# Attention and mixture of experts on one core: the softmax weights transposed by VectorE over DRAM, Q and K carried in pairs

**Profiler page.** How to read it: one execution, slowest core, us unless ns; L and a number is a source line. 1 busy time by engine, 2 the same in 40 slices (tenths; PEclk the granted TensorE clock), 3 DMA queues, 4 the chain that set the end, 5 groups by cost and what they waited for, 6 DMA issues and landing times. The chain is left out here.

```text
span 3764.0 us, 83734 instructions
## 1 busy us (share of the span) xinstructions
PE 3652.9 (97%) x20132; PEld 3169.3 (84%) x20133; DVE 2242.0 (60%) x7065; ACT 2254.3 (60%) x9436; POOL 1103.8 (29%) x1054
## 2 busy tenths in 40 slices
PE   7999999999999997999999999999978999999999
PEld 5888888888888875888888888888867999999998
DVE  5555555555555445888888888888883333333333
ACT  6777777777777766777777777777752222222222
POOL 2222222222222211233333333333323333333343
PEclk9999999999999998999999999999998999999999
DMA  6566665665666656555555555555555545555443
GB/s 212 190 192 194 188 192 190 192 195 186 192 190 193 194 172 196 169 184 182 177 184 180 185 174 180 179 186 178 179 178 146 130 84 114 122 119 114 85 73 54
DMA packets 600210, 623.15 MB, mean 166 GB/s; under 512 B 88399, under 2 KB 395599, under 8 KB 600016
## 3 DMA queue, kind: packets, MB, share of 16 engines
q1 hardware_dynamic: 546368, 554.95, 46.6%
q0 software_dynamic: 34336, 67.28, 9.8%
q10 hardware_dynamic: 19440, 0.15, 0.3%
HBM read 336.99 MB, written 288.76 MB: 166 GB/s over the span
## 5 line engine op out<-in xcount | busy, mean ns | idle before, releaser
L1111 POOL TENSOR_TENSOR p_sb<-p_sb,rden 128x512 f32<-128x512 f32 x256 | 267.0, 1043 | 1969.3 <-DVE rden L1050 1969.3
L833 ACT ACTIVATE p_sb<-ps_s,sbias,sscale 128x128 f32<-128x128 f32 x1024 | 455.6, 455 | 255.6 <-DVE sbias L1024 255.6
L659 PE MATMUL ps_q<-slots,xT_h 128*128 128x512 f32 x1024 | 411.7, 402 | 0.1
L659 PE MATMUL ps_y<-slots 128*128 128x512 f32 x1024 | 399.1, 390 | 9.5 <-DVE slots L1029 9.5
L660 PE MATMUL ps_q<-slots,xT_h 128*128 128x512 f32 x1024 | 399.8, 390 | 0.0
L661 PE MATMUL ps_q<-slots,xT_l 128*128 128x512 f32 x1024 | 399.5, 390 | 0.0
L661 PE MATMUL ps_y<-slots 128*128 128x512 f32 x1024 | 399.4, 390 | 0.0
L660 PE MATMUL ps_y<-slots 128*128 128x512 f32 x1024 | 398.4, 389 | 0.0
L861 ACT ACTIVATE pT<-ps_pt 128x512 f32<-128x512 f32 x256 | 153.2, 598 | 401.1 <-PE ps_pt L752 401.1
L1220 POOL DMA_INDIRECT out<-yw,meta x135 | 213.1, 1578 | 478.5 <-DVE yw L1281 445.1
L920 DVE SCALAR_TENSOR_TENSOR ln_room<-x_rows,w_raw 128x512 f32<-128x512 f32 x512 | 338.7, 689 | 2.3
(11 more groups left out here) (170 smaller groups left out, 9855.3 us busy)
## 6 DMA issues: line engine op xcount, KB each, us to landing
k_moved<-k_blocks SPq DMA_DIRECT2D x256, 256.0 KB, 3.0
q_moved<-q_blocks SPq DMA_DIRECT2D x256, 256.0 KB, 2.6
kT<-k_moved SPq DMA_DIRECT2D x1024, 64.0 KB, 2.0
q_parts<-q_moved SPq DMA_DIRECT2D x1024, 64.0 KB, 2.0
slots<-w_parts SPq DMA_DIRECT2D x64, 352.0 KB, 3.8
ln_room<-in_x SPq DMA_DIRECT2D x64, 256.0 KB, 2.8
c_in<-in_ctxT SPq DMA_DIRECT2D x128, 128.0 KB, 2.9
xT_parts<-xT_h SPq DMA_DIRECT2D x64, 256.0 KB, 2.1
```

What stands on the lines that cost most here:

```text
L659: pe.matmul(out_, a_h, b_h, start=start and i == 0, stop=False)
L833: ins = nc.scalar.activation(p_sb[:, c], ps_s[:, c], ACT.Exp, bias=sbias[:, h:h + 1], scale=sscale[:, n % 2, h:h + 1], accum_out=den[:, h: ...
L1111: nc.gpsimd.tensor_tensor(heads4(p_sb[:, :]), heads4(p_sb[:, :]), over_heads(rden[:, :]), ALU.mult).then_inc(p_scaled, 1)
```

**Timings so far.**

- time, median of 3 runs: 3766.46 us (3763.88 to 3768.12)
- the profiled execution's own time, and its span: 3765.74 us, 3764.0 us
- TensorE busy: 3652.9 us (97%)
- VectorE busy: 2242.0 us (60%)
- ScalarE busy: 2254.3 us (60%)
- GpSimd busy: 1103.8 us (29%)
- DMA, mean over the span: 166 GB/s
- VectorE in 400 to 1000 us (first pass): 305.72 us of 600
- VectorE in 1520 to 2000 us (second pass): 406.44 us of 480

**Task.**

```python
def attention(h, ctx):                    # h = layernorm(x)
    q, k, v = heads(h @ Wq), heads(ctx @ Wk), heads(ctx @ Wv)
    q, k = rmsnorm(q, gq), rmsnorm(k, gk)
    attn = softmax(einsum("bqhd,bkhd->bhqk", q, k) / sqrt(128))
    return einsum("bhqk,bkhd->bqhd", attn, v).reshape(B, S, 2048) @ Wo

x = x + attention(layernorm(x), ctx)
x = x + moe(layernorm(x), router_w, w1, w2)   # top 2 of 8, silu(gate) * up
```

**Change tried.**

- The four transposes of P on TensorE and ScalarE's copy of them go. VectorE turns P (after GpSimd's scaling) in 32x32 blocks at the start of the unit after, one DMA stores it, four DMAs fetch it.
- Q and K of two units are stored and fetched together: one store and four fetches for a pair, instead of for a unit. The landing buffers hold one pair, so the fetch of a pair waits until the scores of the pair before have read it.
- The scores run 3 units behind instead of 2, P*V and Wo 5 instead of 3, V's product 1 instead of 0. The rest of the pipeline (residual, layernorm, routing) moves back by two units, and each pass drains over two more units.
- Loads of x, the context and the residual move from even to odd units in the DMA queue, and so do some of GpSimd's splits.

```diff
-q_blocks, k_blocks = (sb(f"{n}_blocks", [P, 2, 4, 4, 32]) for n in "qk")
-q_parts, kT = (sb(n, [P, 2, 4, 4, 32]) for n in ("q_parts", "kT"))
+q_blocks, k_blocks = (sb(f"{n}_blocks", [P, 4, 2, 4, 32]) for n in "qk")
+q_parts, kT = (sb(n, [P, 4, 2, 4, 32]) for n in ("q_parts", "kT"))
-p_sb, pT = sb("p_sb", [P, 512]), sb("pT", [P, 512])
+p_sb, p_blocks, pT = sb("p_sb", [P, 512]), sb("p_blocks", [P, 4, 4, 32]), sb("pT", [P, 2, 4, 4, 32])
...
-DRAIN = 7 if route else 4
+DRAIN = 9 if route else 6
...
 # SyncE, the DMA queue
+def send_pair(blocks, turned, last, moved, sent):
+    wait(sp, turned, last + 1)
+    sp.dma_start(moved, blocks.rearrange("p j s h r -> p (j s h r)")).then_inc(sent, 16)
+def pair_read(q):
+    wait(sp, q_packed, q.b * 2)
+    wait(sp, s_mm, q.b * 2)
+def fetch_pair(q, moved, sent, to, landed):
+    wait(sp, sent, (q.b + 1) * 16)
+    by_quadrant = moved.rearrange("(i c) (j x) -> j c i x", i=4, j=4)
+    for part in range(4):
+        sp.dma_start(to[part * 32:part * 32 + 32].rearrange("p i s h r -> p i (s h r)"),
+                     by_quadrant[part]).then_inc(landed, 16)
+def send_p(m):
+    wait(sp, p_turned, m.u + 1)
+    sp.dma_start(p_moved[m.s], p_blocks.rearrange("p j h r -> p (j h r)")).then_inc(p_sent, 16)
+def fetch_p(m, pair):
+    wait(sp, p_sent, (m.u + 1) * 16)
+    by_quadrant = p_moved[m.s].rearrange("(i c) (j x) -> j c i x", i=4, j=4)
+    for part in range(4):
+        if part == 3 and pair:
+            pair_read(pair)
+        sp.dma_start(pT[part * 32:part * 32 + 32, m.s, :, :, :].rearrange("p i h r -> p i (h r)"),
+                     by_quadrant[part]).then_inc(p_here[m.s], 16)
...
-if there(u, 1):
-    send(Quad(it, n - 1), q_blocks, q_turned, q_moved, q_sent)
-    fetch(Quad(it, n - 1), k_moved, k_sent, kT, k_here)
-    fetch(Quad(it, n - 1), q_moved, q_sent, q_parts, q_here)
+if there(u, 4):
+    send_p(Quad(it, n - 4))
+if n % 2 == 0 and seq(it, here - 1).there:
+    send_pair(q_blocks, q_turned, u - 1, q_moved, q_sent)
...
+pair = seq(it, here - 1)
+fetched = n % 2 == 0 and pair.there
+if there(u, 4):
+    fetch_p(Quad(it, n - 4), pair if fetched else None)
+elif fetched:
+    pair_read(pair)
+if n % 2 == 0:
+    if fetched:
+        fetch_pair(pair, q_moved, q_sent, q_parts, q_here)
+        fetch_pair(pair, k_moved, k_sent, kT, k_here)
...
-if there(u):
-    send(Quad(it, n), k_blocks, k_turned, k_moved, k_sent)
+if n % 2 == 1 and there(u):
+    send_pair(k_blocks, k_turned, u, k_moved, k_sent)
...
 # TensorE, after K of u
+if there(u, 5):
+    m = Quad(it, n - 5)
+    wait(pe, p_here[m.s], (m.before + 1) * 64)
+    wait(pe, v_out, u - 4)
+    wait(pe, o_lo, u - 5)
+    for h in range(4):
+        c = slice(h * P, (h + 1) * P)
+        mm = pe.matmul(ps_o[:, c].rearrange("p (i r) -> p i r", i=4), v_sb[:, (n - 5) % VB, c],
+                       pT[:, m.s, :, h, :], start=True, stop=True)
+    mm.then_inc(o_mm, 1)
...
-if there(u, 2):
-    wait(pe, p_scaled, u - 1)
-    wait(pe, pt_out, u - 2)
-    four(lambda c: pe.transpose(ps_pt[:, c], p_sb[:, c], ident[:, :])).then_inc(pt_mm, 1)
...
 # ScalarE
-if there(u, 2):
-    wait(act, pt_mm, u - 1)
-    wait(act, o_mm, u - 2)
-    nc.scalar.activation(pT[:, :], ps_pt[:, :], ACT.Copy).then_inc(pt_out, 1)
...
 # VectorE, the start of a unit
+if there(u, 4):
+    wait(dve, p_scaled, u - 3)
+    wait(dve, p_sent, (u - 4) * 16)
+    nc.vector.transpose(p_blocks.rearrange("p j h r -> p h j r"),
+                        p_sb.rearrange("p (h j c) -> p h j c", h=4, j=4)).then_inc(p_turned, 1)
 if there(u, 1):
     wait(dve, q_sq, u)
...
```

More of the change, by code:

```diff
@@ L64, in rounds @@
     body(1)
-    with eng.Fori(2, n - 1) as i:
+    body(2)
+    with eng.Fori(3, n - 1) as i:
         body(i)
@@ L120, in build @@
     xT_parts = nc.dram_tensor("xT_parts", (2, T, DIM), F32).ap()
-    q_moved, k_moved = (nc.dram_tensor(f"{n}_moved", (2, P, 512), F32).ap() for n in "qk")
+    q_moved, k_moved = (nc.dram_tensor(f"{n}_moved", (P, 1024), F32).ap() for n in "qk")
+    p_moved = nc.dram_tensor("p_moved", (2, P, 512), F32).ap()
     w1_parts = nc.dram_tensor("w1_parts", (2, E * DIM, I2), F32).ap()
@@ L439, in sems @@
                     return [sem(n) for n in names.split()]
-                ps_q, ps_k, ps_v, ps_qt, ps_s, ps_pt, ps_o, ps_y = (
+                ps_q, ps_k, ps_v, ps_qt, ps_s, ps_o, ps_y = (
                     ctx.enter_context(nc.psum_tensor(f"{n}_{pass_}", [P, 512], F32))
-                    for n in ("ps_q", "ps_k", "ps_v", "ps_qt", "ps_s", "ps_pt", "ps_o", "ps_y"))
+                    for n in ("ps_q", "ps_k", "ps_v", "ps_qt", "ps_s", "ps_o", "ps_y"))
                 x_here, c_here, res_here = sems("x0 x1"), sems("c0 c1"), sems("res0 res1")
@@ L451, in attention_pass @@
                 w_hi, w_lo = sems("w_hi w_lo")
[L453 to L460, removed]
+                k_mm, v_mm, q_mm, s_mm, o_mm, wo_mm = sems("k_mm v_mm q_mm s_mm o_mm wo_mm")
+                k_sq, q_sq, v_out, rs_ln, rs_guess, exp_done, o_hi = sems(
+                    "k_sq q_sq v_out rs_ln rs_guess exp_done o_hi")
+                k_turned, q_turned, p_turned, q_packed = sems("k_turned q_turned p_turned q_packed")
+                q_sent, k_sent, p_sent = sems("q_sent k_sent p_sent")
+                q_here, k_here = sems("q_here k_here")
+                p_here = sems("p_here0 p_here1")
                 norm_step, max_step, k_scaled, rden_done, o_lo = sems(
@@ L501, in roots @@
                 def roots(u):
-                    return there(u) or there(u, 4 if route else 1)
+                    return there(u) or there(u, 6 if route else 1)
                 def to_last(u):
@@ L526, in load_c @@
                     def load_c(q):
-                        wait(sp, c_split, q.b - 1)
+                        wait(sp, c_step, (q.b - 1) * 2)
                         sp.dma_start(c_in[:, q.s, :, :],
@@ L574, in store_ew @@
                     def store_ew(it):
-                        sp.wait_ge(ew_hi, it + 1)
-                        sp.wait_ge(ew_lo, it + 1)
+                        wait(sp, ew_hi, it + 1)
+                        wait(sp, ew_lo, it + 1)
                         for part, buf in zip(ew_dst, (ew_h, ew_l)):
@@ L618, in unit @@
                                 load_c(seq(it, here + 2))
[L619 to L624, removed]
-                        if there(u):
-                            send(Quad(it, n), k_blocks, k_turned, k_moved, k_sent)
[L627 to L630, removed]
+                            if seq(it, here - 2).there:
+                                load_res(seq(it, here - 2))
+                        if n % 2 == 0:
+                            if first_pass and seq(it, here).there:
+                                store_xt(seq(it, here))
+                            if route and seq(it, here - 4).there:
+                                store_n(seq(it, here - 4))
+                        pair = seq(it, here - 1)
[4 more added lines that the diff above has]
+                            pair_read(pair)
+                        if n % 2 == 0:
+                            if fetched:
+                                fetch_pair(pair, q_moved, q_sent, q_parts, q_here)
+                                fetch_pair(pair, k_moved, k_sent, kT, k_here)
+                        elif seq(it, here - 3).there:
+                            store(seq(it, here - 3))
+                        if n == 1 and there(u, 4):
+                            store_ew(it - 1)
+                            if there(u):
+                                load_ew(it)
+                        if n % 2 == 1 and there(u):
+                            send_pair(k_blocks, k_turned, u, k_moved, k_sent)
                         if isinstance(u, int) and u == NU:
@@ L689, in unit @@
                         if there(u):
-                            wait(pe, c_split, here.b + 1)
+                            wait(pe, c_step, (here.b + 1) * 2)
                             weights(u, UP_TO_K)
@@ L695, in unit @@
                                                for c in range(NCC)], True, True).then_inc(k_mm, 1)
-                        if there(u, 3):
-                            wait(pe, pt_out, u - 2)
[L699 to L702, removed]
-                        if there(u, 2):
[L705 to L708, removed]
+                        if there(u, 5):
[8 more added lines that the diff above has]
+                            mm.then_inc(o_mm, 1)
+                        if there(u, 3):
+                            m, q = Quad(it, n - 3), seq(it, (n - 3) // 2)
+                            wait(pe, q_packed, u - 2)
+                            wait(pe, k_here, (q.b + 1) * 64)
+                            wait(pe, exp_done, u - 3)
                             for h in range(4):
@@ L711, in unit @@
                                                qT[:, h, :, :].rearrange("p i r -> p (i r)"),
-                                               kT[:, m.s, :, h, :], start=True, stop=True)
```

(134 more changed lines are left out.)

42 lines of the change are left out of this document (15 added, 27 removed).

**Outcome.** New time over old: 1.032, so slower.

The changed kernel takes 3888.66 us (median of 4 runs, 3870.12 to 3891.86) against 3765.17 us: ratio 1.032, 95% interval 1.0291 to 1.0349. It is slower by 123 us, where 18 us were forecast, and lies above the range.

A forecast was written before the change was run, and what follows sets the result against it. It took TensorE to bound both passes, VectorE close behind in the second and its bound after the change. The sum was -56 + 56 + 18 = +18 us, so 3783 us, range 3722 to 3835.

The forecast's parts named there:

- the DMA queue would keep up: Both passes: pairs halve the fetches of Q and K, as many as P adds, so the queue was given no cost.
- The first pass was to gain 56 us: First pass: VectorE is half idle, so all of the transposes' 0.44 us a unit shows, 128 x 0.44 = -56 us.
- VectorE's loop: Second pass: it grows from 20.9 to 21.8 us a pair, above TensorE's 20.0; 64 pairs cost about +56 us.
- the wait for TensorE: Second pass: VectorE's waits for the product with Wo, 0.48 us a pair, taken off its 20.9 us.
- VectorE's wait for ScalarE before K's turn stays: Second pass: 49.9 us (1.16 a pair) stays, as ScalarE's work there starts from VectorE's own bias.
- Fill and drain: Ends of both passes: draining over two more units, with P's trip in the chain, costs +8 and +10 us.

**Why the prediction was wrong.**

It forecast +18 us and 123 were measured; the sign was right, the size and the main cause were not.

**The main cause is P's fetch, which stands ahead of K's in the DMA queue.** With the fetch of P alone left out, the kernel took 3769 us, as long as the kernel before (ratio 1.0009, 0.9999 to 1.0018): 120 of the 123 us. What the change gains and what else it costs cancel. With P's fetch in the same place but moving a quarter of its bytes the kernel took 3894 us, so it is not the bytes. SyncE issues everything in order: at an even unit it waits until P has been turned, stores P and then Q, issues four fetches of P, which hold it 2.28 us, then four of Q, then four of K. In one pair K's issue comes 6.65 us after the store of P, in one without P's fetch 5.24 us (1011.47 to 1016.71 us of that trace). In the first pass the wait for P's store to land adds nothing to this, as P's fetch is issued 0.1 us after the entry before it; what delays K there is the time that the four fetches hold the queue. K lands 3.6 us after its issue, in the median, with and without P's fetch. So it lands after TensorE has done P*V, and the scores wait.

As the scores start the softmax, whose result is the next P to be turned and stored, the wait closes a loop: in the first pass five pairs in a row, by the scores that wait, take 21.5 us each (792.38 to 899.72 us), where TensorE alone needs 20.4. That VectorE's turn of P is part of this loop is shown by a run in which it turned only 32 of the 512 columns: the first pass went from 21.44 to 20.97 us a pair.

One link of the chain belongs to the pairs and not to P: K's fetch, twice as large, lands 3.6 us after its issue where it took 2.0 before. Without P's fetch this cost the first pass nothing (0.3 us of waits for K in 600). Whether P's fetch would have cost as much with K still fetched for each unit was not tried.

The Trainium skill, DMA: Bandwidth & Descriptors, section Anatomy of one DMA — SWDGE (gpsimd) path, says that the DMA engines do not wait for semaphores: such a wait happens on the sequencer that issues, before the transfer is handed on. The trace agrees in so far as P's fetch moved K's issue (6.65 us after P's store, not 5.24) and not the time from issue to landing (3.6 us).

**First step that failed: that the DMA queue would keep up ("I take the DMA queue to keep up").** The sum counted transfers (pairs save as many fetches as P adds) and left out the order in which they depend on each other. The first pass was to gain 56 us and lost 8. The gain itself was sized rightly: without P's fetch the first pass took 1278.2 us instead of 1336.3, 58 less, and ran at 20.43 us a pair instead of 21.36. The 0.88 us a pair (two units, one sequence) that the transposes had held TensorE were freed and turned into 0.85 us of waiting for K.

**Second pass: the number came out, its reason did not.** +56 us were forecast from VectorE's loop, which was to get longer than TensorE's by P's turns, and +52.7 measured; that the two are close is luck. Of the 52.7, VectorE's loop gives 22: without P's fetch the pass takes 1345.6 us against 1323.3 (21.35 us a pair over its middle, not 21.8), and VectorE then waits for TensorE only 7.4 us in 900. The forecast took 900 us for 43 pairs, 20.9 us each, where the pass ran at 21.10; it added 1.4 us a pair for the turns and took off only the wait for TensorE. It missed that GpSimd's splits, which the change moves, had lengthened VectorE's routing instructions by 0.65 us a pair (409 to 202 ns, 397 to 159 ns). With the wait for TensorE that went (0.48 to 0.07 us a pair) and two turns of about 0.64 us from start to start, the sum is 21.10 - 0.65 - 0.41 + 1.28 = 21.3. The Trainium skill, SBUF — State Buffer, section SBUF: two separate sides, has a VectorE instruction with two SBUF inputs and a GpSimd instruction that reads SBUF exclude each other for a whole instruction; the trace of the kernel before agrees, as the long ones, of 0.62 and 0.63 us, lie beside GpSimd's splits of 0.61 and 0.74.

The other 30 us of the second pass come with P's fetch. Two limits lie close together there, VectorE's loop and the wait for K: with P fetched, cutting VectorE's turn to 32 of 512 columns left the pass as a whole no shorter (1384.6 us; its ordinary pairs fell, its long ones grew), and without the fetch the same cut took 35 us off (1345.6 to 1310.3).

Part of the 30 us lies in long pairs with a lower clock. Seven pairs between 1948.8 and 2759.2 us took 23.0 to 23.9 us, where most take 21 to 21.5. In each, TensorE waited 1.8 to 3.0 us for K, and within 2 us of the end of that wait its granted clock fell from 2.4 to 1.2 GHz for part of the pair (mean 0.93 from 1948.8 to 1972.6 us). The kernel before shows no such fall in its second pass; without P's fetch there are two such pairs in the same part of the pass (26.5 and 23.2 us). Not every long wait was followed by one: a pair with a wait of 2.4 us took 22.8 us at full clock (1668.1 to 1691.0 us).

**That VectorE's wait for ScalarE before K's turn stays was right.** 49.9 us in 900 became 45.0.

**Fill and drain were mis-sized.** 18 us were forecast for the longer drains of the two passes. The start grew by 24.6 us and the stretch between the passes by 18.1, while the end grew by 0.8: 43 us. With P not fetched and only 32 of its columns turned they stay within 3 us of that. Part of it shows as TensorE's first scores, which start at 55.9 us instead of 45.4. The granted clock is low in these stretches in both kernels (0.91 before and 0.88 after up to the first residual addition, 0.79 and 0.78 between the passes), so more time there is also more time at a low clock. How the 43 us divide between the deeper lags and the fetch in pairs was not tried.

In sum, for the profiled executions: -58 (transposes, first pass) + 22 (VectorE, second pass) + 39 (fill and drain without P's fetch, and the rest) = +4 us without P's fetch, and 101 us by it: 66 in the first pass, 30 in the second, 4 in the start. One thing stays open: in the second pass the last of K's four fetches landed up to 6.6 us after its issue (median 4.1; 4.0 to 5.1 before the seven long pairs); why these transfers are slow the runs don't say.

**What to carry to other kernels.**

When work moves from an engine to a trip over DRAM, follow the trip through the queue that issues it: write down for each entry what it waits for, and add up the chain from the last result it needs to the first use behind it. Counts of transfers can be equal while the chain is not (546368 packets in the hardware queue before and after here). In this kernel neither another order nor another queue was free: with Q and K ahead of P, P was late (+143 us), and with P issued by ScalarE the issue itself stood before the softmax (+138 us).

**What was not expected of the hardware.**

Issuing four transfers of P held a queue for 1.8 to 2.3 us whether each moved 64 or 16 KB. On ScalarE it put 3.1 us before each softmax. In the section Issuing engines are not separate DMA queues of the page DMA: Bandwidth & Descriptors, the Trainium skill says that several issuing engines save only the sequencer's time to start a transfer, usually small beside the transfer; here that time was what mattered, and moving it to ScalarE lost 138 us.

TensorE's granted clock fell from 2.4 to 1.2 GHz within a pass after single waits of 1.8 to 3.0 us, so a late transfer could cost more than the wait itself. Two pairs of the second pass in which TensorE waited 2.4 and 2.3 us for K took 22.8 us at full clock (from 1668.1 us) and 23.8 us at a mean of 0.93 (from 1948.8 us).
